# Four up products before the last down product, and two row units with their maxima before the routing

### What does this kernel compute?

```python
x = x + L0_xattn(layernorm(x), ctx)   # sliding window, 16 heads of 8, softmax
x = x + L0_ffn(layernorm(x))          # 8-bit rows, ternary weights, conv, silu:
    # h = bit_linear(x, w1)           # 128 -> 512: the up products
    # h = silu(depthwise_conv(h)); out = bit_linear(h, w2)
x = x + L1_xattn(layernorm(x), ctx)   # 16 heads of 64, no softmax
x = x + L1_moe(layernorm(x))          # 16 experts of 64, routing to 4, and a shared one
    # y = sum_e combine[e] * (silu(x@w_gate[e]) * (x@w_up[e])) @ w_down[e]
```

### Which lines change?

The second pair of up products gets another bank (`HB[1]`, which is MB[2], a bank that the combine products use) and is issued right after the first pair; both halves are scaled into `hs` by VectorE before it adds the output. The transposes into F[1] now wait for the output addition. Row units 0 and 1 are issued before the transposes that open the routing (`route`); units 2 and 3 stand behind the products of chunks 2 and 3, and units 4 to 7 stay where they were. On VectorE the maxima 0 and 1 are taken before the routing, 2 and 3 inside it, and 4 to 7 behind chunks 3 to 6. The l2 normalisation moves from before the routing to behind chunk 4 and the statistics of `front(t + 2)`.

```diff
--- before.py
+++ after.py
@@ -220,6 +220,7 @@
         CB = [MB[2][:, :], O[:, :, :].rearrange("p a s -> p (a s)")]
         Y = F[1]
         SUMS = [MB[0][:, 0:P], MB[2][:, 0:P]]
+        HB = [F[0], MB[2]]
         OV = [O[:, 0, :], MB[2][:, 0:S]]
 
 
@@ -901,17 +902,19 @@
                 if f == 0:
                     have(pe, "q1T_sb", b)
                 else:
-                    have(pe, "out_sb", b - 1)
+                    have(pe, "cb_sb", b - 1, 2)
                 for i in range(2):
                     c = 2 * f + i
-                    last = pe.matmul(F[f][:, S * i:S * i + S], w1q[:, P * c:P * c + P], q1T[:, :],
+                    last = pe.matmul(HB[f][:, S * i:S * i + S], w1q[:, P * c:P * c + P], q1T[:, :],
                                      start=True, stop=True)
                 last.then_inc(sem["h_ps"], 1)
 
             def ffn_turn(b):
                 have(pe, "silu", b)
-                for t in range(T):
-                    have(pe, "h_sb", b, t)
+                have(pe, "h_sb", b)
+                for t in range(T):
+                    if t == 1:
+                        have(pe, "out_sb", b - 1)
                     for c in range(HC):
                         last = pe.transpose(F[t][:, P * c:P * c + P], hc[:, c, P * t:P * t + P], ident[:, :])
                     last.then_inc(sem["hT_ps"], 1)
@@ -1052,13 +1055,11 @@
                     if rows is not None:
                         row_unit(rows, k)
 
-                scores(0)
                 gate_up(b, 2)
-                scores(1)
+                scores(2)
                 gate_up(b, 3)
-                scores(2)
+                scores(3)
                 gate_up(b, 4)
-                scores(3)
                 turn_weights(b)
                 gate_up(b, 5)
                 combine(b, 0)
@@ -1086,6 +1087,7 @@
                 down(b, 7)
                 if up is not None:
                     ffn_up(up, 0)
+                    ffn_up(up, 1)
                 down(b, 8)
 
             def setup_bo():
@@ -1146,9 +1148,7 @@
 
             def iteration(t, stage1=True, stage2=True, nxt=True):
                 if stage2:
-                    mix(t - 1, 0, 1)
-                    ffn_up(t - 1, 1)
-                    mix(t - 1, 1, 3)
+                    mix(t - 1, 0, 3)
                 if nxt:
                     front(t + 1)
                 if stage2:
@@ -1192,6 +1192,9 @@
                     gram_values(t, 1)
                     out_proj(t)
                     gram_values(t, 2)
+                if nxt:
+                    row_unit(t + 1, 0)
+                    row_unit(t + 1, 1)
                 if stage2:
                     route(t - 1)
                 if stage1:
@@ -1238,6 +1241,7 @@
                 pe.wait_ge(s_fix, 5)
                 ffn_in(0)
                 ffn_up(0, 0)
+                ffn_up(0, 1)
 
             wait_made(pe, s_const, CONSTS, "identb")
             front(0)
@@ -1384,7 +1388,7 @@
                     have(dve, "q1b_sb", b)
                     have(dve, "c_all", b - 1)
                 have(dve, "h_ps", b, f)
-                v.tensor_tensor(hs[:, 2 * f:2 * f + 2, 1:S + 1], F[f][:, :].rearrange("p (c s) -> p c s", c=2),
+                v.tensor_tensor(hs[:, 2 * f:2 * f + 2, 1:S + 1], HB[f][:, :].rearrange("p (c s) -> p c s", c=2),
                                 q1b[:, None, :].broadcast_to([P, 2, S]), ALU.mult).then_inc(sem["h_sb"], 1)
 
             def ffn_conv(b, half):
@@ -1463,9 +1467,9 @@
 
                 n = [0]
                 between = {7: lambda: gate_by_up(b, 0), 10: lambda: gate_by_up(b, 1),
-                           16: lambda: rows is None or row_max(rows, 0),
+                           16: lambda: rows is None or row_max(rows, 2),
                            18: lambda: gate_by_up(b, 2),
-                           20: lambda: rows is None or row_max(rows, 1)}
+                           20: lambda: rows is None or row_max(rows, 3)}
 
                 def link(ins, wait=True):
                     ins.then_inc(sem["gate"], 1)
@@ -1646,8 +1650,6 @@
                 assert setv[0] == SV_SUMS, setv[0]
 
             def iteration(t, stage1=True, stage2=True, nxt=True, nxt2=True, second=False):
-                if stage2:
-                    ffn_take(t - 1, 1)
                 if second:
                     dve.wait_ge(loaded["moe"], N_MOE)
 
@@ -1679,19 +1681,23 @@
                     norm_apply("l4", x3, t - 1)
                 if stage1:
                     ffn_norm(t)
-                    norm_apply("l2", x1, t)
+                if nxt:
+                    row_max(t + 1, 0)
+                    row_max(t + 1, 1)
                 if stage2:
                     route(t - 1, t + 1 if nxt else None)
                     for c in (3, 4):
                         gate_by_up(t - 1, c)
                         if nxt:
-                            row_max(t + 1, c - 1)
+                            row_max(t + 1, c + 1)
                     if nxt2:
                         front(t + 2)
+                    if stage1:
+                        norm_apply("l2", x1, t)
                     for c in range(AHEAD, MC):
                         gate_by_up(t - 1, c)
-                        if nxt:
-                            row_max(t + 1, c - 1)
+                        if nxt and c < MC - 2:
+                            row_max(t + 1, c + 1)
                         if nxt2 and c == MC - 2:
                             front_apply(t + 2)
                         if stage1 and c == AHEAD:
@@ -1701,6 +1707,7 @@
                     max_parts(t + 1)
                 if stage1:
                     ffn_take(t, 0)
+                    ffn_take(t, 1)
                 if stage2:
                     finish(t - 1)
 
@@ -1725,6 +1732,7 @@
                     row_max(1, k)
                 max_parts(1)
                 ffn_take(0, 0)
+                ffn_take(0, 1)
 
             fill_first()
             fill_small()
```

### What did one profiled run look like?

One profiled execution on the slowest core, in us unless ns is written; L12 is line 12 of the kernel. 1 busy time (PEld: TensorE's weight loads), 2 busy tenths in 40 slices (PEclk: granted clock), 3 DMA queues, 4 the chain that ended last, 5 costly groups with the idle time before them and its releaser, 6 DMA issues.

```text
span 420.1 us, 14324 instructions
## 1 busy us (share of the span) xinstructions
PE 361.5 (86%) x5508; PEld 276.3 (66%) x5508; DVE 301.7 (72%) x1031; ACT 198.4 (47%) x403; POOL 115.9 (28%) x185
## 2 busy tenths in 40 slices
PE   2868997999998999989999999999999998883496
PEld 1835785776766677767776677667676766673375
DVE  6735567868787878788787888687868786676352
ACT  5504413743484358434753476436653554362033
POOL 3502413231522160226032513332232303130205
PEclk9976998999999999999999999999999999896579
DMA  6663261131013100310041003200220000000000
GB/s 201 180 127 100 61 193 61 40 88 39 2 37 105 39 2 27 109 37 0 14 112 47 0 14 87 61 11 14 62 72 1 14 3 4 1 13 2 0 0 13
DMA packets 21852, 20.95 MB, mean 50 GB/s; under 512 B 4409, under 2 KB 19001, under 8 KB 21817
## 3 DMA queue, kind: packets, MB, share of 16 engines
q1 hardware_dynamic: 21112, 18.06, 15.3%
q10 hardware_dynamic: 704, 2.43, 2.0%
HBM read 16.09 MB, written 4.24 MB: 48 GB/s over the span
## 4 chain that ended last, share of the span: by engine, by line
PE 41%; DVE 27%; issue 19%; POOL 6%; ACT 3%; DVEq 2%; DMA 1%; SPq 0%; POOLq 0%; ACTq 0%
PE F L1043 7%; DVE l_xn_s L1300 3%; POOL l_rs_s L458 3%; PE A L832 3%; PE M L1011 2%; DVE hc L1394 2%; PE M L1012 2%; PE M L875 2%; PE M L1143 2%; PE F L1011 2%; DVE am L1411 2%; DVE hc L1398 2%; PE A L826 2%; PE F L1012 2%; DVE rden_s L1341 1%
## 5 line engine op out<-in xcount | busy, mean ns | idle before, releaser
L489 POOL TENSOR_TENSOR inter<-inter,cbs 128x256 f32<-128x256 f32 x64 | 45.1, 735 | 81.2 <-ACT cbs L651 80.4
L1325 DVE TENSOR_REDUCE mx<-A 128x4 f32<-128x384 f32 x64 | 35.3, 553 | 14.4 <-PE A L832 14.0
L1043 PE MATMUL F<-md_s,inter 128*128 128x128 f32 x288 | 44.0, 282 | 0.5 <-POOL inter L489 0.5
L1043 PEld LDWEIGHTS F<-md_s,inter 128*128 128x128 f32 x288 | 38.4, 192 | 4.8 <-POOL inter L489 2.4
L576 ACT ACTIVATE PT<-A 128x512 f32<-128x512 f32 x64 | 34.5, 591 | 10.3 <-PE A L856 10.3
L455 POOL TENSOR_TENSOR l_ve_s<-l_mv_s,eps 128x2 f32<-128x2 f32 x32 | 6.3, 198 | 110.2 <-DVE l_mv_s L1295 110.2
L644 ACT ACTIVATE ga<-M 128x256 f32<-128x256 f32 x48 | 18.4, 383 | 38.0 <-PE M L1012 38.0
L1300 DVE TENSOR_SCALAR l_xn_s<-x_s,l_mv_s,l_rs_s 128x128 f32<-128x128 f32 x64 | 25.7, 443 | 13.9 <-POOL l_rs_s L458 13.8
L1011 PE MATMUL M<-x4T,mg_s 128*128 128x256 f32 x96 | 32.8, 426 | 0.0
L469 POOL TENSOR_TENSOR rem<-qk,parts_s 128x512 f32<-128x512 f32 x8 | 9.3, 1164 | 84.7 <-ACT qk L562 84.7
L1012 PE MATMUL M<-x4T,mu_s 128*128 128x256 f32 x96 | 30.0, 395 | 0.0
(11 more groups left out here) (250 smaller groups left out, 871.5 us busy)
## 6 DMA issues: line engine op xcount, KB each, us to landing
K<-kd SPq DMA_DIRECT2D x44, 80.0 KB, 2.6
Q<-qd SPq DMA_DIRECT2D x48, 64.0 KB, 2.6
qd<-parts_s SPq DMA_DIRECT2D x24, 64.0 KB, 1.5
kd<-parts_s SPq DMA_DIRECT2D x24, 64.0 KB, 1.6
x_s<-in_x SPq DMA_DIRECT2D x8, 128.0 KB, 2.1
ctxT_s<-in_ctxT SPq DMA_DIRECT2D x8, 128.0 KB, 2.2
ctxn<-in_ctx SPq DMA_DIRECT2D x8, 128.0 KB, 2.3
ctx_all<-in_ctxT SPq DMA_DIRECT2D x1, 1024.0 KB, 6.8
```

The lines of the kernel that those rows point to most:

```text
L489: pool.tensor_tensor(inter[:, c, :], inter[:, c, :], cbs[:, c % 4, :], ALU.mult)\
L1043: last = pe.matmul(Y[:, P * t:P * t + P], inter[:, c, P * t:P * t + P], md[:, c, :], start=(c == 0 and t == 0), stop=(c == MC - 1), skip_g ...
L1325: v.tensor_reduce(mx[:, HG * hg:HG * hg + HG, t], A[(k + 1) % 2][:, 0:HG * KT] .rearrange("p (h c) -> p h c", c=KT), AX.X, ALU.max).then_i ...
```

### How long did it take before?

| | |
|---|---|
| time, median of 3 runs | 421.24 us (419.87 to 423.62) |
| profiled execution, its own time | 421.84 us |
| its span | 420.1 us |
| granted TensorE clock, mean | 0.947 |
| TensorE busy (matmul) | 361.5 us, 86% |
| VectorE busy | 301.7 us, 72% |
| ScalarE busy | 198.4 us, 47% |
| GpSimd busy | 115.9 us, 28% |
| chain that ended last | TensorE 41%, VectorE 27%, issue 19%, GpSimd 6% |
| one steady iteration (second half of `hs` written at 203.68 and at 247.41 us) | 43.73 us |
| busy between 227 and 234 us (7 us, routing) | TensorE 6.36, VectorE 6.32 us |
| busy between 234 and 246 us (12 us, experts) | TensorE 12.00, VectorE 9.39, GpSimd 6.50 us |

### Did it help?

Change in run time: +4.7%.

The changed kernel took 441.78 us (median of 4 runs, 438.71 to 443.24) beside 422.43 us (419.87 to 423.63) for the kernel before: a ratio of 1.0472, with a 95% interval of 1.0427 to 1.0518. The profiled execution took 443.24 us, with a span of 441.5 us. Some executions of a kernel come out over 1.5% above its fastest one; ratios here leave those out, medians do not.

What follows compares the result with a forecast made beforehand. A 43.7 us iteration's chain runs through VectorE and the norms to the routing, then a hardly idle TensorE. Five iterations lose 1.9 us, the sixth 1.0, the last two gain 1.2: 421.2 + 9.5 + 1.0 - 1.2 = 430.5; predicted 429.5, range 423.5 to 433.5.

Steps and rivals of the forecast that it cites:

- main cause: VectorE behind the routing: maximum 4 waits 1.8 us for unit 4 in an in-order queue, so statistics slip to about 238.7.
- what follows the FFN's quantisation: Quantisation ends near 245 instead of 240; next weightings, transposes and up products follow; an iteration ends 1.9 us later, net.
- The boundary: Between iterations: second up pair, issued early, lets the convolution start some 0.45 us sooner in eight iterations: 3.6 us.
- In front of the routing: Two row units make logits about 0.35 us later; routing starts at the same time; TensorE reaches turned weights 1.4 us early.
- the fourth down product: On TensorE at 240.29: waits about 0.95 us because GpSimd's fourth weighting, delayed by the statistics, begins near 240.5.
- The l2 normalisation: On VectorE: 0.9 us of work now also standing before the FFN's quantisation.
- The other side: VectorE's waits vanish in slack before the last down products; about 417 us; faster by over 1% given 0.08.

### Why was the prediction right in direction and too small?

The forecast was 429.5 us (423.5 to 433.5; its sum gave 430.5) with slower as the likeliest side; the kernel took 441.8 us beside 422.4. Direction and main cause were right. Two steps failed: what follows the FFN's quantisation was taken 1 us an iteration too short, and the clock was not in the sum at all.

**The main cause was named and is shown.** On VectorE the row maxima 4 to 7 were put ahead of work that others wait for, while their score units on TensorE stayed behind the routing weights. VectorE works in order, so it stood still for units 4, 5 and 6 (1.88, 1.41 and 2.28 us in one iteration). The Trainium skill, page "TensorE: Matmul & The Clock Gate", in the table that opens it, says that VectorE's and GpSimd's queues are strict first-in, first-out; the trace agrees, with those waits ahead of statistics that did not have to wait for their input when they were put first. With nothing but these four maxima put back at their old places the changed kernel took 421.9 us, as the kernel before, 421.9. The stretch from the routing to the first write of `hs` was 18.94 us before, 22.23 after at the full clock, and 18.96 with the maxima put back.

**The boundary.** Issuing the second pair of up products early was to give 0.45 us an iteration. It gave 0.3: with that half of the change alone the kernel took 418.7 us beside 421.9. The convolution starts 0.59 us sooner, but the first key products of the attention do not: they now wait 0.65 us for the transfer that brings the row maxima into Q, which had been hidden behind the old wait.

**In front of the routing.** The prediction had the two units and the earlier maxima move nothing there. That held: from `hs` to the routing it took 24.5 us in the steady iterations, with the units moved or not, once the up products were early; and the wait of 1.4 us for the routing weights came out as 1.58 us. It failed at the start: in the first two iterations of the changed kernel's trace a unit that now stands earlier waited 1.19 and 1.50 us for the transfer of K. The prediction had nothing for this. With the units moved, the maxima put back and TensorE's wait for the weights filled the kernel took 422.1 us, and in its trace it loses against the one with the up products alone (418.7 us) only in these first two iterations.

**The step that failed: what follows the quantisation.** Up to there the sum held. The statistics were to make the fourth down product wait 0.95 us; it waited 1.06. The quantisation was to end about 11.1 us behind the turned routing weights; it ended 11.2 us behind them (308.97 against 297.79 us). The prediction then let the next weighting, its down product and the FFN's transposes follow. Its 1.9 us an iteration, net of the boundary's 0.45, puts the transposes about 12.7 us behind the weights, where the kernel before had them at 10.3 (244.22 against 233.88). They started at 311.41, 13.6 us behind. Two things make this 1 us. The gate product, the weighting and the down product in between took 1.98 us (308.97 to 310.95), where the spacing that such steps have without waits (0.33, 0.73 and 0.45 us) adds up to 1.51. And the transposes also wait for the gate product of chunk 8, which has to leave bank F[0] first: it is the last of five VectorE steps behind the quantisation, ended at 311.35 us, and left TensorE 0.46 us idle. Net of the boundary an iteration lost 3.0 us (3.29 - 0.27) where 1.9 was forecast.

The l2 normalisation, which was counted at 0.9 us in front of the quantisation, costs nothing by itself: it stayed there when the maxima were put back, and the stretch was 18.96 us.

**The term that was missing: the clock.** In the kernel before the granted clock was 1.00 in every steady iteration. In the changed kernel TensorE waited five times an iteration, and in four of the iterations of the profiled execution the clock fell to about half, which is the lower of its two levels, 1.2 GHz: for some 3 us in three of them (0.52 from 249.5 to 253.0 us, behind a wait of 1.58 us) and for some 7 us in one. Those iterations took 23.35 to 23.73 us from the routing to `hs` instead of the 22.23 us of the one at the full clock: 5.4 us in sum, put down here to the clock. The Trainium skill, page "TensorE: Matmul & The Clock Gate", section "Part 1: The HAM clock gate", says that the half rate is what an idle array falls back to; here it was granted behind short waits, yet not behind each: the fifth iteration waited as long and kept 1.00. It does not hang on the longest wait: with that filled by three spare products the kernel still took 441.8 us, and in its trace the clock fell behind the later waits (0.69 from 218 to 221 us). With the maxima back and the wait filled, five iterations ran at 1.00. What decides behind which wait the clock falls stays open.

**The sum.** Five iterations at 3.29 us, 1.25 in the sixth and -0.84 in the seventh make 16.9 us, the clock 5.4, the stretches in front of the routing -0.9: 21.4 us, the difference of the two profiled spans (the medians differ by 19.4). The prediction's sum was 9.5 + 1.0 - 1.2 = 9.3 us. Of the 12 us that it lacks, 5.6 are the five iterations at 3.0 instead of 1.9 us, 5.4 the clock, and some 1.1 lie in the first and the last iterations.

**The other side.** That VectorE's waits might vanish in slack was the strongest way to a gain. They did not: TensorE had no idle time in that stretch before, and the delayed steps stood in front of something it needs. The parts can't be added up one by one. With the statistics put ahead of maxima 4 and 5 alone an iteration at the full clock came down by 1.31 us (runs of 431.1 to 440.3 us), with maximum 6 behind the quantisation alone by 0.61 us (437.9 us).

### What carries over to other kernels?

Before a consumer is moved up in an in-order queue, look up when its producer is issued on the other engine: an item that waits there holds up all that stands behind it, and the cost is found by following those items, not the consumer. Follow the delayed steps through each bank that must be freed; the last one in the queue, and not the longest, can be what the next stage waits for. Where a change opens waits on a TensorE that had hardly any, count the clock as well: half the rate for about 3 us cost 1.1 to 1.5 us here, as much as a wait.

### What did the runs show of the hardware?

A VectorE step of two columns can take four times as long beside GpSimd. `cl<-am` (128 x 2) took 0.17 us in the changed kernel's iteration 5, when GpSimd waited. With maximum 6 moved behind the quantisation it took 0.68 us when it started 0.06 us after a weighting on GpSimd (300.87 against 300.81 us), and it ended as that weighting of 0.72 us did. The next such step, `iv<-cl`, was held in the same way beside the next weighting (0.56 us instead of 0.21), but the reciprocal between the two kept its 0.17 us: not every step is held. The Trainium skill, page "SBUF — State Buffer", section "SBUF: two separate sides", says that VectorE and GpSimd share a pair of ports, used only by some of VectorE's steps, which one of the two holds for a whole instruction while the other is blocked; these rows agree. The quantisation took 3.1 us there instead of 1.9, which is part of why moving it into VectorE's wait gained only 0.6 us; the other part is maximum 6 behind it, and a wait of 0.44 us at maximum 7.

The clock was not tied to one place: with the longest wait filled its fall was seen behind other waits (0.69 from 218 to 221 us, behind waits of 1.06 and 0.46 us), and the time stayed at 441.8 us.
